# Router's logits as eight more columns of attention's and the gated unit's output weights, and attention copied ahead of exp

## What was changed

The columns of w_route are made to sum to zero (`flat_route`, with the sums from `route_sums`). The result is multiplied once, on the chip, into attention's output weights (`o_route`), into the gated unit's output weights and into its bias (`gau_route`), whose transposed forms come from memory as three more inputs. The products are kept as eight more columns of w_o, w_gau and b_gau, so that h1, h1_plus, h2 and x3 are 200 columns wide and the last eight columns of x3 are the logits, each token's shifted by one number that is the same for all experts. `route` is gone; `logits_out` copies from x3. ScalarE copies transposed attention and works tanh 5 ahead of exp of subtile 2 in `both` and `last`. The small tables that queries and keys need are loaded first and have a semaphore of their own. Left out of the diff are the new semaphores and shapes, the memory places of the new tiles, and the slices `0:EMB` on the norms' statistics and on the stores of h2 and x3.

```diff
 MIXED = 6
+WIDE = EMB + NE
...
     att_end = kept.at
-    h1 = kept("h1", [P, SUB, EMB])
+    h1 = kept("h1", [P, SUB, WIDE])
...
-    w_o = kept("w_o_sb", [HC + 1, 2, EMB])
+    w_o = kept("w_o_sb", [HC + 1, 2, WIDE])
     rel_bias = kept("rel_bias_sb", [P, P])
-    w_gau = kept("w_gau_sb", [P, EC, EMB])
-    b_gau = kept("b_gau_sb", [P, EMB])
-    w_route = kept("w_route_sb", [P, 2, NE])
+    w_gau = kept("w_gau_sb", [P, EC, WIDE])
+    b_gau = kept("b_gau_sb", [P, WIDE])
     rope_tab = kept("rope_tab", [P, 3, 2, L])
-    h1_plus = kept("h1_plus", [P, SUB, EMB])
+    h1_plus = kept("h1_plus", [P, SUB, WIDE])
...
     weights = [(t, d["w_uv"][:, i]) for i, t in enumerate(uv_raw)]
+    query_weights = [(head_mask, d["head_mask"]), (qk_gain, d["qk_gain"]), (qk_shift, d["qk_shift"]), (rope, d["rope"])]
     weights += [
-        (head_mask, d["head_mask"]),
-        (w_o, d["w_o"]), (gamma, d["ln_gamma"]), (beta, d["ln_beta"]),
-        (qk_gain, d["qk_gain"]), (qk_shift, d["qk_shift"]), (rope, d["rope"]), (rel_bias, d["rel_bias"]),
-        (w_gau, d["w_gau"]), (w_route, d["w_route"]), (consts, d["consts"]),
+        (w_o[:, :, 0:EMB], d["w_o"]), (gamma, d["ln_gamma"]), (beta, d["ln_beta"]), (rel_bias, d["rel_bias"]),
+        (w_gau[:, :, 0:EMB], d["w_gau"]), (w_route, d["w_route"]), (consts, d["consts"]),
     ]
+    weights += [(w_o_turned, d["w_o_turned"]), (w_gau_turned, d["w_gau_turned"]), (b_gau_turned, d["b_gau_turned"])]
...
             sp.dma_start(tile, src).then_inc(qkv_in, 16)
+        for tile, src in query_weights:
+            sp.dma_start(tile[:], src).then_inc(query_weights_in, 16)
...
             sp.dma_start(tile[:], src).then_inc(weights_in, 16)
-        sp.dma_start(b_gau[:], d["b_gau"].broadcast_to([P, EMB])).then_inc(weights_in, 16)
+        sp.dma_start(b_gau[:, 0:EMB], d["b_gau"].broadcast_to([P, EMB])).then_inc(weights_in, 16)
...
             pool.wait_ge(h1_plus_act, SUB * g + SUB)
-            pool.tensor_tensor(h1_plus[:], h1_plus[:], b_gau[:].unsqueeze(1).broadcast_to([P, SUB, EMB]), ALU.add)\
+            pool.tensor_tensor(h1_plus[:], h1_plus[:], b_gau[:].unsqueeze(1).broadcast_to([P, SUB, WIDE]), ALU.add)\
...
             rope_second(g)
+            pool.wait_ge(route_columns, 3)
...
             least(act, h1_plus_act, SUB * g)
-            act.activation(h1[:, s, :], psum[:, 5, 2 * P:2 * P + EMB], ACT.Copy).then_inc(h1_ready, 1)
+            act.activation(h1[:, s, :], psum[:, 5, 2 * P:2 * P + WIDE], ACT.Copy).then_inc(h1_ready, 1)
...
             act.wait_ge(x3_turned, 2 * g + j + 1)
-            least(act, route_done, 2 * g)
...
             least(act, x3_turned, 2 * g)
+            least(act, logits_read, g)
...
             residual(b)
-            exp(g, 2)
...
             tanh_of(b, 5)
+            exp(g, 2)
...
             residual(b)
-            exp(g, 2)
...
             tanh_of(b, 5)
+            exp(g, 2)
...
         conv_out(0, 1)
-        act.wait_ge(weights_in, ALL_WEIGHTS)
+        act.wait_ge(query_weights_in, 64)
...
         v_out(0, 1)
+        act.wait_ge(weights_in, ALL_WEIGHTS)
...
             if s == 0:
-                least(pe, logits_read, g - 1)
+                least(pe, x3_t_ready, 2 * (g - 1))
...
             pe.wait_ge(att_t_ready, SUB * g + s + 1)
-            two(psum[:, 5, 2 * P:2 * P + EMB], lambda k, j: att_t[0:k, s % 2, j, :], lambda k, j: w_o[0:k, j, :]).then_inc(proj_done, 1)
+            two(psum[:, 5, 2 * P:2 * P + WIDE], lambda k, j: att_t[0:k, s % 2, j, :], lambda k, j: w_o[0:k, j, :]).then_inc(proj_done, 1)
...
                 for c in range(EC):
-                    m = mm(psum[:, 7 - half, EMB * (s % 2):EMB * (s % 2) + EMB], gated[:, c, P * s:P * s + P],
+                    m = mm(psum[:, 7 - half, WIDE * (s % 2):WIDE * (s % 2) + WIDE], gated[:, c, P * s:P * s + P],
...
                 pe.wait_ge(h1_ready, h1_count)
+                least(pe, x3_t_ready, 2 * g)
...
-        def route(g, subtiles):
-            pe.wait_ge(x3_t_ready, 2 * g + 2)
-            for s in subtiles:
+        def route_sums():
+            for j in range(2):
+                k = TAIL if j else P
+                m = mm(psum[:, 5, 0:NE], sums[0:k, :], w_route[0:k, j, :], j == 0, j == 1)
+            m.then_inc(route_products, 1)
+        def o_route():
+            pe.wait_ge(route_flat, 1)
+            for half in range(2):
+                at = O_ROUTE_AT + NE * half
...
                     k = TAIL if j else P
-                    m = mm(psum[:, 5, NE * s:NE * s + NE], x3_t[0:k, j, P * s:P * s + P], w_route[0:k, j, :], j == 0, j == 1)
-            m.then_inc(route_done, 1)
+                    m = mm(psum[0:HC + 1, 5, at:at + NE], w_o_turned[0:k, j, half, :], w_route_flat[0:k, j, :], j == 0, j == 1)
+            m.then_inc(route_products, 1)
+        def gau_route():
+            pe.wait_ge(fold_ready, N_FOLDS)
+            for c in range(EC):
+                at = NE * c
+                for j in range(2):
+                    k = TAIL if j else P
+                    mm(psum[:, 7, at:at + NE], w_gau_turned[0:k, j, P * c:P * c + P], w_route_flat[0:k, j, :], j == 0, j == 1)
+            pe.wait_ge(route_flat, 2)
+            for j in range(2):
+                k = TAIL if j else P
+                m = mm(psum[:, 7, B_ROUTE_AT:B_ROUTE_AT + NE], sums[0:k, :], b_route[0:k, j, :], j == 0, j == 1)
+            m.then_inc(route_products, 1)
...
             conv(g + 1, (5, 6))
+            gau_route()
...
             qk(g + 1, 1)
+            pe.wait_ge(route_columns, 3)
...
             pv(g + 1, 0)
-            route(b, (0, 1))
             scores(g + 1, 2)
-            route(b, (2, 3))
...
                 if first_use(ys_bank, m) and ys_bank(m) == 5:
-                    pe.wait_ge(logits_read, G)
+                    pe.wait_ge(x3_t_ready, 2 * G)
...
             uv(g, 4)
-            route(b, (0, 1))
-            route(b, (2, 3))
...
             ys(5, (1,))
-            route(g, (0, 1))
-            route(g, (2, 3))
...
         pe.wait_ge(const_ready, N_CONST)
+        route_sums()
...
         turn_probs(0, 1)
+        o_route()
...
         pv(0, 1)
+        pe.wait_ge(route_columns, 1)
...
             if c == 0:
-                least(dve, route_done, 2 * g)
...
             s = slice(2 * half, 2 * half + 2)
-            dve.tensor_tensor(h2[:, s, :], psum[:, 7 - half, 0:2 * EMB].rearrange("p (s e) -> p s e", e=EMB),
+            dve.tensor_tensor(h2[:, s, :], psum[:, 7 - half, 0:2 * WIDE].rearrange("p (s e) -> p s e", e=WIDE),
...
         def logits_out(g):
-            dve.wait_ge(route_done, 2 * g + 2)
-            dve.tensor_copy(logits_all[:, bass.ds(SUB * g, SUB), :], psum[:, 5, 0:SUB * NE].rearrange("p (s e) -> p s e", e=NE)).then_inc(logits_read, 1)
+            dve.wait_ge(x3_ready, SUB * g + SUB)
+            dve.tensor_copy(logits_all[:, bass.ds(SUB * g, SUB), :], x3[:, :, EMB:WIDE]).then_inc(logits_read, 1)
+        def flat_route():
+            dve.wait_ge(route_products, 1)
+            dve.scalar_tensor_tensor(w_route_flat[:], psum[:, 5, 0:NE].unsqueeze(1).broadcast_to([P, 2, NE]), -1.0 / EMB,
+                                     w_route[:], ALU.mult, ALU.add).then_inc(route_flat, 1)
+            dve.wait_ge(route_flat, 1)
+            dve.tensor_tensor(b_route[:], w_route_flat[:], b_gau_turned[:].unsqueeze(2).broadcast_to([P, 2, NE]), ALU.mult).then_inc(route_flat, 1)
+        def o_route_out():
+            dve.wait_ge(route_products, 2)
+            dve.tensor_copy(w_o[:, :, EMB:WIDE], psum[0:HC + 1, 5, O_ROUTE_AT:O_ROUTE_AT + 2 * NE].rearrange("p (h e) -> p h e", e=NE)).then_inc(route_columns, 1)
+        def gau_route_out():
+            dve.wait_ge(route_products, 3)
+            dve.tensor_copy(w_gau[:, :, EMB:WIDE], psum[:, 7, 0:EC * NE].rearrange("p (c e) -> p c e", e=NE)).then_inc(route_columns, 1)
+            dve.tensor_copy(b_gau[:, EMB:WIDE], psum[:, 7, B_ROUTE_AT:B_ROUTE_AT + NE]).then_inc(route_columns, 1)
...
             tok_lo_out(g + 1, 1)
+            gau_route_out()
...
         tok_lo_out(0, 1)
-        dve.wait_ge(weights_in, ALL_WEIGHTS)
+        dve.wait_ge(query_weights_in, 64)
...
         qk_out(0)
+        dve.wait_ge(weights_in, ALL_WEIGHTS)
...
         shift(0, 1)
+        flat_route()
...
         probs_t_out(0, 1)
+        o_route_out()
...
     w_o = halves(wo.reshape(PAIRS, 2, HD, EMB).transpose(1, 0, 2, 3).reshape(EMB, EMB), bo)
+    w_o_turned = np.zeros((P, 2, 2, HC + 1), np.float32)
+    w_o_turned[:, 0], w_o_turned[:TAIL, 1] = (w_o.transpose(2, 1, 0)[c] for c in (slice(0, P), slice(P, EMB)))
+    w_gau_turned = np.zeros((P, 2, E_GAU), np.float32)
+    w_gau_turned[:, 0], w_gau_turned[:TAIL, 1] = a["L0_attn_o_W"].T[:P], a["L0_attn_o_W"].T[P:]
```

(44 more changed lines are left out.)

## The computation

```python
B, CH, IMG, PATCH, EMB, HEADS, NE, TOPK = 64, 3, 128, 16, 192, 12, 8, 2
t = conv(x, conv_w, stride=PATCH) + conv_b                 # 64 images x 64 tokens x 192
q, k, v = heads(t @ wq.T + bq), heads(t @ wk.T + bk), heads(t @ wv.T + bv)
h1 = (softmax(q @ k.T * scale) @ v) @ wo.T + bo

def gated_unit(x):                                         # x = layernorm(h1)
    xn = layernorm(x) * ln_gamma + ln_beta
    u, v, base = split(silu(xn @ uv_W + uv_b))             # 384, 384, 128
    q, k = rope(base * gamma_qk + beta_qk)
    a = square(relu(q @ k.T / L + w_rel))
    return (u * (a @ v)) @ o_W + o_b + x
h2 = h1 + gated_unit(layernorm(h1))

x3 = layernorm(h2)
logits = x3 @ Wr.T                                         # router, 8 experts, top 2
y = sum(gate[e] * (relu(x3 @ W1[e].T + b1[e]) @ W2[e].T + b2[e]) for e in top2(logits))
out = h2 + y + 0.2 * (relu(x3 @ sW1.T + sb1) @ sW2.T + sb2)
```

## The kernel as it stood

| what | value |
|---|---|
| time before, median of 3 runs | 922.62 us (921.66 to 927.58) |
| the profiled execution | 923.47 us, span 921.5 us |
| TensorE (PE) busy | 849.3 us, 92% |
| VectorE (DVE) busy | 587.8 us, 64% |
| ScalarE (ACT) busy | 458.9 us, 50% |
| GpSimd (POOL) busy | 316.9 us, 34% |
| mean granted clock of TensorE | 0.983 |

### One profiled run, no edit

One profiled execution on the slowest core, in us unless ns is written; L12 is line 12 of the kernel. 1 busy time (PEld: TensorE's weight loads), 2 busy tenths in 40 slices (PEclk: granted clock), 3 DMA queues, 4 the chain that ended last, 5 costly groups with the idle time before them and its releaser, 6 DMA issues.

```text
span 921.5 us, 18462 instructions
## 1 busy us (share of the span) xinstructions
PE 849.3 (92%) x5652; PEld 785.5 (85%) x5653; DVE 587.8 (64%) x1199; ACT 458.9 (50%) x931; POOL 316.9 (34%) x420
## 2 busy tenths in 40 slices
PE   4877999999999999998899999989999999999994
PEld 3666887888888887887889999989999999999994
DVE  4577877678686777877976578854444444444441
ACT  5446455364654546455544334435555555555551
POOL 3002022130221303113166477604444544544442
PEclk9899999999999999999999999999999999999997
DMA  7610015060330604832233499752333333333321
GB/s 251 206 70 1 1 60 200 0 257 0 125 132 0 257 0 179 291 130 92 97 102 96 144 279 309 227 194 44 53 51 51 51 44 51 49 50 53 38 38 18
DMA packets 53199, 98.85 MB, mean 107 GB/s; under 512 B 10162, under 2 KB 43540, under 8 KB 50196
## 3 DMA queue, kind: packets, MB, share of 16 engines
q1 hardware_dynamic: 36916, 77.87, 25.8%
q0 software_dynamic: 14448, 18.06, 10.9%
q10 hardware_dynamic: 1792, 2.36, 0.7%
HBM read 72.36 MB, written 48.40 MB: 131 GB/s over the span
## 4 chain that ended last, share of the span: by engine, by line
PE 53%; issue 14%; DVE 13%; POOL 10%; DMA 3%; ACT 3%; SPq 2%; DVEq 0%; POOLq 0%; ACTq 0%
PE psum L139 17%; PE psum L1691 15%; PE psum L1224 14%; POOL slot_rows L742 5%; DVE row_max L1775 2%; DVE rope L1835 2%; SPq L495 1%; PE psum L1521 1%; DVE probs L1778 1%; DMA slot_rows<-w_sb,rows 1%; DVE att L1797 1%; DVE u_t L1830 1%; DMA x_slot<-slot_rows 1%; PE psum L1650 1%; POOL coef L665 1%
## 5 line engine op out<-in xcount | busy, mean ns | idle before, releaser
L1691 PE MATMUL psum<-w_sb,h_t 128*128 x852 | 144.8, 326 | 0.0
L820 POOL DMA_INDIRECT out<-y_slot,tokens x71 | 111.2, 1567 | 94.9 <-ACT y_slot L1189 62.5
L1691 PEld LDWEIGHTS psum<-w_sb,h_t 128*128 128x128 f32 x852 | 137.5, 190 | 0.0
L661 POOL TENSOR_TENSOR coef<-coef,minus_half 128x4 f32<-128x4 f32 x8 | 8.2, 1021 | 241.6 <-DVE coef L1813 241.6
L139 PE MATMUL psum<-xs_t_hi,ws_hi 128*128 128x256 f32 (+1 forms) x291 | 83.7, 288 | 3.1 <-DVE xs_t_both L2069 2.1
L139 PE MATMUL psum<-xs_t_rest,ws_rest 97*128 97x256 f32 (+1 forms) x291 | 82.8, 284 | 0.0
L139 PE MATMUL psum<-xs_t_lo,ws_hi 128*128 128x256 f32 (+1 forms) x291 | 82.6, 284 | 0.0
L139 PE MATMUL psum<-xs_t_both,ws_both 128*128 128x256 f32 (+1 forms) x291 | 82.5, 284 | 0.0
L139 PE MATMUL psum<-xs_t_hi,ws_lo 128*128 128x256 f32 (+1 forms) x291 | 82.1, 282 | 0.0
L2286 DVE TENSOR_SCALAR h_t<-psum 128x512 f32<-128x512 f32 (+1 forms) x39 | 25.1, 644 | 77.2 <-PE psum L139 77.2
L742 POOL DMA_INDIRECT slot_rows<-w_sb,rows x64 | 65.8, 1028 | 19.3 <-issue 17.8
(11 more groups left out here) (307 smaller groups left out, 2422.7 us busy)
## 6 DMA issues: line engine op xcount, KB each, us to landing
slot_rows<-pad_rows SPq DMA_DIRECT2D x8, 3104.0 KB, 14.5
w_sb<-patches SPq DMA_DIRECT2D x7, 1536.0 KB, 6.7
w<-w SPq DMA_DIRECT2D x8, 1152.0 KB, 8.5
x_slot<-slot_rows SPq DMA_DIRECT2D x32, 194.0 KB, 2.5
w_sb<-w POOLq DMA_DIRECT2D x8, 576.0 KB, 6.9
out_rows<-h_of_groups SPq DMA_DIRECT2D x16, 192.0 KB, 3.5
out<-out_rows SPq DMA_DIRECT2D x16, 192.0 KB, 3.4
h_of_groups<-h SPq DMA_DIRECT2D x6, 384.0 KB, 2.5
```

What stands on the lines that cost most here:

```text
L820: pool.indirect_dma_start(out=d["out"], out_offset=bass.IndirectOffsetOnAxis(ap=tokens[:, at:at + 1], axis=0), in_=y_slot[:, at, 1, :], in ...
L1691: m = pe.matmul(psum[:, row_tiles(s)[j], 0:EMB], h_t[par][:, c, P * j:P * j + P], w2[:, bass.ds(e, 1), c, :].rearrange("p a n -> p (a n)") ...
```

## A guess before measuring

VectorE was taken to bound the loop, late weights the start, TensorE and then GpSimd's row sends the last groups. 922.6 - 3.8 (start) + 0.5 (loop) - 2.2 (last groups) = 917.1 us, range 911.5 to 922.

## On the chip

The kernel needs nearly the same time, 0.45% more.

| | before | after |
|---|---|---|
| time, median of 18 runs each | 922.45 us (918.13 to 928.83) | 927.93 us (921.42 to 931.31) |
| ratio, after to before | | 1.0045, 95% interval 1.0026 to 1.0064 |
| profiled execution: time, span | 923.47, 921.5 us | 928.97, 926.9 us |
| TensorE instructions | 5652 | 5552 |
| TensorE busy | 849.3 us | 844.1 us |

The change made the kernel slower by about 0.45%, 5.5 us by the medians. TensorE had a hundred instructions less to do, and the clock that it was granted fell.

What follows compares the result with a forecast made beforehand.

Steps and rivals of the forecast that it cites:

- the term for the loop: Steady loop, six passes: almost none of the router's 2.4 us per group returns, as VectorE sets the pace; about +0.5 us.
- Start: Kernel start: q copied about 2.2 us sooner, scores 3.5 us sooner, clock staying up, less new products and copies; net -3.8 us.
- Wider columns: Steady loop: eight more columns in 40 matmuls cost up to 0.25 us.
- Last part: Last groups: group 6's router pays in full, 2.4 us, until the coefficients; the last group's gives nothing; net -2.2 us.
- Order on ScalarE: Steady loop: copying attention ahead of exp ends no wait that decides; no gain of its own.
- The path to the slower side: Longer weight list denies the scores their earlier start; added columns and copies cost 0.4 us per pass; about 925 us.

## Review

### Why the prediction was wrong

The forecast was 917.1 us, and 911.5 to 922 as range, with the time on the faster side. Measured were 927.93 us against 922.45, slower by 0.45%.

**Main cause.** The router's two stretches on TensorE stood in a part of each pass in which VectorE sets the pace. Removing them saved nothing there; it turned 2.4 us of matmuls into idle time, 3.5 us in all ahead of the gated unit's product of q and k (2.07 and 1.42 us). In or just behind that idle time the granted clock fell to half in every pass, for 3.4 or 6.8 us. The next products of the gated unit and the transposes, and in three passes the product of q and k itself (2.07 us instead of 1.16), ran at half speed, and these do set the pace from there: in the first pass the stretch from that product to the next convolution took 10.46 us in place of 7.87. Five passes took 290.91 us in place of 279.67. With sixteen useless matmuls of the same forms put back in that place of each pass, clock and passes came back (280.69 us) and the kernel took 918.29 us, where the kernel before had 921.64 in the same set of runs. The same matmuls at a place without a gap gave 947.52 us: the idle time stayed, and with it the fall of the clock. The Trainium skill, page "TensorE: Matmul & The Clock Gate", section "HAM oscillation — how this bites in real kernels", describes a loop that is throttled again in each round by a wait; there the wait is for a DMA, here it is for VectorE. This trace agrees that the fall comes back in each round, five times in five passes.

**The step that failed** is the term for the loop. The prediction said that almost none of the 2.4 us would come back, because VectorE works without a gap, that the wider columns cost up to 0.25 us a pass, and that six passes sum to +0.5 us. Its first half was right. What is missing is the next question: what does TensorE do in the time that is set free? It was taken to be free of cost, though the prediction itself had put a price on the same thing at the start of the kernel, where 3.55 us of idle time are followed by scores at half clock. Measured is +11.2 us over five passes, where the forecast had +0.5 us over six.

**The other terms** came out near the forecast in sum, some of them by luck.

- Start, forecast -3.8 us: -3.5 us at the convolution of group 2. Copying q when its own tables are there, 2.2 us sooner, closed the idle time ahead of the scores, but they started 2.2 us sooner and not 3.5. The clock did not stay up, as forecast; it fell for 3.4 us, earlier, over the products of queries and keys (in the kernel before it fell for 6.8 us). The size is that of one pair of executions: that convolution starts at 105.45, 105.69 or 108.38 us in three profiles with the changed start, and at 109.22 or 111.22 us in two with the old one.
- Wider columns, forecast up to 0.25 us a pass: 0.2 us, from passes of 56.14 us with the clock up against 55.93.
- Last part, forecast -2.2 us up to the coefficients of the last group: -3.1 us with the matmuls put back in the loop, but -0.9 us in the changed kernel. The clock fell twice in that part of it: near 446 us behind the gap of the loop's sixth pass, and near 456. From the product of q and k to the coefficients it took 79.88 us, against 77.75 with the matmuls put back and no fall. In the kernel before it fell once, at 487.4 us just behind the router's own row of sixteen short matmuls, a price of that router which the forecast did not count. From the coefficients to the first slot, where the forecast had nothing, the changed kernel gained 1.9 us, most of it in one shorter wait for stored rows (4.21 us against 6.86); no run shows why it was shorter, and other profiles have that stretch at 85.0 to 88.8 us.
- Order on ScalarE, forecast to end no wait that decides: with it undone the kernel took 926.9 us, and the idle time merely stood ahead of another matmul (2.71 us).
- Sum: without the fall of the clock the forecast is near the kernel with the useless matmuls, which took 918.29 us against the 917.1 forecast. The agreement is in part luck: against the kernel before in the same set of runs, 921.64 us, that is 3.4 us less, and the forecast was 5.5 us less.

**The path to the slower side** that the prediction named, weights arriving late and wider columns, gave 925 us, near the measured time, by a mechanism that did not occur.

**Still open.** Whether the fall can be avoided without added work. With TensorE's wait for the logits copy put back into the changed kernel, it took 923.9 us, and with ScalarE's old order put back too single times lay at 918 and at 929 us; removing the router's matmuls from the loop of the kernel before left three of five passes at full clock with a gap of 2.0 us. An idle time of that length is thus followed by a fall in some passes and in some executions and not in others, and no run shows what decides it.

### What to carry to other kernels

Before work is taken off TensorE, ask which engine sets the pace at that place. If it is another one, the removed matmuls become idle time, and two to three and a half microseconds of it may cost more than they saved, since the clock can fall and the matmuls behind the gap run at half speed. A lower mean of the granted clock (0.969 against 0.983 here) says only that it fell somewhere; the view by stretches shows where. Then look at what sets the pace behind that place, and test a suspected fall by putting useless matmuls into the gap.

### What the runs showed of the hardware

- The granted clock fell in each of five passes that had 2.06 or 2.07 and then 1.18 or 1.42 us of idle time with 0.4 to 0.7 us of matmuls between them, and in each of five with a single gap of about 2.2 us (2.0 us in the kernel before without its router: two passes of five). It didn't fall behind 0.52 and 0.72 us, nor, elsewhere in the run with the matmuls put back, behind single gaps of 1.77 and 2.08 us (at 437.50 and 447.89 us).
- The fall can come inside the idle time or behind it: 0.65 us before the end of a gap of 2.21 us (at 149.3 us), 0.2 us into the second gap of the changed kernel (at 152.8 us), or 1.2 us after the matmuls had begun again (at 272.3 us, the product of q and k having started at 271.08).
- The half clock lasted 3.4 or 6.8 us each time, in all profiles up to the first slots, and in the changed kernel a pass with 6.8 us of it was 0.6 to 1.0 us longer than one with 3.4 us (58.34 to 58.74 against 57.70 to 57.76).
- It also fell, for 3.4 us, with no idle time ahead of it, 0.2 us behind a row of sixteen matmuls of eight columns each that took 2.5 us (183.89 to 186.39, fall at about 186.6), while two rows of eight such matmuls with the scores between them left it up. The kernel before shows the same twice in its last part: rows of sixteen ended at 486.7 and 530.9 us, and the clock fell at 487.4 and 531.8.
- A single core's time can have two clusters 10 us apart, 918 and 929 us, with the same program on the same chip; the mean granted clock was 0.976 to 0.980 in the one and 0.963 in the other.
